# A selective scan with experts beside it: dx taken from the softplus sum in PSUM, delta's first column set by ScalarE, and the B, C and delta projections one step earlier

### What is the reference?

```python
x = L0_attn_x                                   # (1, 4096, 256)
xn = _layernorm(x, axis=-1)
# mixer, d_inner 512, 16 states:
xz = einsum('bld,ed->ble', xn, in_proj_w);  x_in, z = split(xz, 2)
x_in = silu(causal_conv4(x_in, conv_w) + conv_b)
dbc = einsum('bld,ed->ble', x_in, x_proj_w)     # delta_in (512), B (16), C (16)
delta = softplus(einsum('bld,ed->ble', delta_in, dt_proj_w) + dt_proj_b)
# per row t:  h = exp(delta * A) * h + (delta * x_in) * B;   y = sum over states of h * C + D * x_in
mix = einsum('ble,de->bld', y * silu(z), out_proj_w)
# experts: softmax gate, the two best of 8, each gelu(xn @ w1[e]) @ w2[e], weighted
out = x + mix + experts
```

### Which lines change?

VectorE adds softplus's two parts into `pj` rather than into `delta`, and multiplies dx from `pj` at once. ScalarE then copies `pj` to `delta` and frees the bank, and ScalarE also writes the constant of delta's first column, from a small tile. The two halves are done at the end of step 8 and within step 12. The B and C projection stands at step 5, the delta projections at steps 6 and 9, softplus at 8 and 11, and the addition of the output projection to the residual at the end of step 5.

```diff
-ADD_X_AT = 6
+ADD_X_AT = 5
-BC_AT = 6
-BC_COPY_AT = 7
-DELTA_AT = (7, 10)
-SOFTPLUS_AT = (9, 11)
-LOG_AT = (9, 12)
-DX_AT = (10, 12)
+BC_AT = 5
+BC_COPY_AT = 6
+DELTA_AT = (6, 9)
+SOFTPLUS_AT = (8, 11)
+LOG_AT = (8, 12)
+DELTA_COPY_AT = (9, 12)
 FIRST_AT = (14, 13)
-RESET_AT = 14
...
+        reset = sb("reset", [P, CT])
...
+            nc.gpsimd.memset(reset[:], RESET).then_inc(const_ready, 1)
...
                 ins.then_inc(first_ready, 1)
+                act.wait_ge(first_ready, J)
+                set_first(J, par)
+
+            def set_first(J, par):
+
+                nc.scalar.activation(delta[:, par, :, 0], reset[:], ACT.Copy).then_inc(decay_ready, 1)
...
+            def copy_delta(J, par, pair):
+
+                act.wait_ge(dx_ready, 2 * J + pair + 1)
+                nc.scalar.activation(delta[:, par, 2 * pair:2 * pair + 2, :].rearrange("p c t -> p (c t)"), pj[:],
+                                     ACT.Copy).then_inc(pj_free, 1)
...
                         if k in SOFTPLUS_AT:
                             softplus(J + 1, 1 - ci, SOFTPLUS_AT.index(k))
+                        if k in DELTA_COPY_AT:
+                            copy_delta(J + 1, 1 - ci, DELTA_COPY_AT.index(k))
+                        if k == FIRST_AT[ci]:
+                            first_decay(J + 1, 1 - ci)
                         if k in Z_COPY_AT:
                             copy_z(J + 1, 1 - ci, Z_COPY_AT.index(k))
-                        if k == FIRST_AT[ci]:
-                            first_decay(J + 1, 1 - ci)
...
-            def add_log(J, ci, pair):
+            def finish_delta(J, ci, pair):
 
                 dve.wait_ge(sp_log, 2 * J + pair + 1)
-                part = delta[:, ci, 2 * pair:2 * pair + 2, :].rearrange("p c t -> p (c t)")
-                nc.vector.tensor_tensor(part, part, pj[:], ALU.add).then_inc(pj_free, 1)
-
-            def make_dx(J, ci, pair):
-
-                dve.wait_ge(pj_free, pj_ahead(J, PJ_DT + pair) + 1)
                 part = slice(2 * pair, 2 * pair + 2)
-                nc.vector.tensor_tensor(dx[:, ci, part, :], delta[:, ci, part, :], xin[:, ci, part, :], ALU.mult
-                                        ).then_inc(dx_ready, 1)
-
-            def reset_first(J, ci):
-
-                wait(dve, first_ready, J)
-                dve.wait_ge(dx_ready, 2 * J + 2)
-                nc.vector.memset(delta[:, ci, :, 0:1], RESET).then_inc(decay_ready, 1)
+                nc.vector.tensor_tensor(pj[:], delta[:, ci, part, :].rearrange("p c t -> p (c t)"), pj[:], ALU.add
+                                        ).then_inc(sp_sum, 1)
+                dve.wait_ge(sp_sum, 2 * J + pair + 1)
+                nc.vector.tensor_tensor(dx[:, ci, part, :], pj[:].rearrange("p (c t) -> p c t", c=2),
+                                        xin[:, ci, part, :], ALU.mult).then_inc(dx_ready, 1)
```

More of the change, by code:

```diff
@@ L255, in mamba_moe_kernel @@
         conv_first, tap_done, xin_ready = sem("conv_first"), sem("tap_done"), sem("xin_ready")
-        sp_abs, sp_exp, sp_log, dx_ready = sem("sp_abs"), sem("sp_exp"), sem("sp_log"), sem("dx_ready")
+        sp_abs, sp_exp, sp_log, sp_sum, dx_ready = (
+            sem("sp_abs"), sem("sp_exp"), sem("sp_log"), sem("sp_sum"), sem("dx_ready"))
         z_ready = sem("z_ready")
@@ L278, in mamba_moe_kernel @@
         N_W = 7
-        N_CONST = 4
+        N_CONST = 5
         def dve_states(g, kk):
@@ L754, in _ @@
             copy_T(8)
+            copy_delta(0, 0, 0)
             copy_T(9)
             softplus(0, 0, 1)
+            copy_delta(0, 0, 1)
+            act.wait_ge(const_ready, N_CONST)
+            act.wait_ge(pj_free, pj_ahead(0, PJ_DT + 1) + 1)
+            set_first(0, 0)
             for J in range(10, 13):
@@ L1008, in _ @@
             nc.vector.tensor_scalar(a_neg[:], a_neg[:], -1.0, A_TOP, ALU.mult, ALU.min).then_inc(a_ready, 1)
-            add_log(0, 0, 0)
-            make_dx(0, 0, 0)
+            finish_delta(0, 0, 0)
             normalize(range(NT - 4, NT))
-            add_log(0, 0, 1)
-            make_dx(0, 0, 1)
-            reset_first(0, 0)
+            finish_delta(0, 0, 1)
             def body(g, first=False, last=False):
@@ L1032, in body @@
                         skip_term(g, (kk - 5) // STEPS, (kk // 4 - 1) % CT)
-                    if k == ADD_X_AT and not at_zero:
-                        add_x(J - 1)
                     if prep and k == LOG_AT[1]:
-                        add_log(J + 1, 1 - ci, 1)
+                        finish_delta(J + 1, 1 - ci, 1)
                     dve.wait_ge(scan_done, K + 1)
@@ L1062, in body @@
                         later_taps(J + 1, 1 - ci, TAPS_AT.index(k))
+                    if k == ADD_X_AT and not at_zero:
+                        add_x(J - 1)
                     if prep and k == LOG_AT[0]:
[L1064 to L1068, removed]
+                        finish_delta(J + 1, 1 - ci, 0)
             body(0, first=True)
```

### What does the profiler show before the change?

One profiled execution on the slowest core, in us unless ns is written; L12 is line 12 of the kernel. 1 busy time (PEld: TensorE's weight loads), 2 busy tenths in 40 slices (PEclk: granted clock), 3 DMA queues, 4 the chain that ended last, 5 costly groups with the idle time before them and its releaser, 6 DMA issues.

```text
span 1399.3 us, 21110 instructions
## 1 busy us (share of the span) xinstructions
PE 1189.5 (85%) x6308; PEld 1016.0 (73%) x6308; DVE 1211.5 (87%) x1364; ACT 1011.5 (72%) x2013; POOL 1145.7 (82%) x1096
## 2 busy tenths in 40 slices
PE   5695756399999989989999989989999989969877
PEld 2584545278888787878888787977888877857765
DVE  5478898788899989998999988998899989999995
ACT  1553454377897978888897978887898978866653
POOL 2234877788899989998999989988899989968875
PEclk9978878599999999999999999999999999989989
DMA  9762512834636463645546463644636463534643
GB/s 307 268 250 111 189 70 81 307 93 158 200 119 217 127 216 109 199 141 159 196 124 220 126 213 106 204 137 145 208 118 231 126 205 109 200 117 141 210 120 91
DMA packets 105551, 233.30 MB, mean 167 GB/s; under 512 B 14944, under 2 KB 62560, under 8 KB 103136
## 3 DMA queue, kind: packets, MB, share of 16 engines
q1 hardware_dynamic: 94000, 211.37, 46.3%
q0 software_dynamic: 6144, 16.79, 3.7%
q10 hardware_dynamic: 5296, 3.79, 0.9%
HBM read 190.75 MB, written 41.16 MB: 166 GB/s over the span
## 4 chain that ended last, share of the span: by engine, by line
PE 39%; DVE 32%; ACT 12%; issue 6%; POOL 5%; DMA 3%; ACTq 1%; SPq 1%; DVEq 0%; POOLq 0%
DVE hs L1028 17%; PE m L1238 14%; PE m L1250 7%; DVE prod L1048 5%; PE ysum L1194 5%; ACT hs L731 4%; PE pj L1147 4%; DVE dx L974 3%; ACT L812 2%; PE pj L1158 2%; DVE u L990 2%; POOL rows_d L504 2%; POOL u L536 2%; PE pj L1166 2%; DVE dx L948 2%
## 5 line engine op out<-in xcount | busy, mean ns | idle before, releaser
L536 POOL TENSOR_TENSOR u<-dx,bc 128x1024 f32<-128x1024 f32 (+2 forms) x256 | 576.0, 2250 | 116.8 <-DVE hs L1028 82.7
L1028 DVE TENSOR_TENSOR_SCAN hs<-hs,u 128x1024 f32<-128x1024 f32 x256 | 586.5, 2291 | 61.1 <-ACT hs L731 32.8
L731 ACT ACTIVATE hs<-delta,a_neg 128x256 f32<-128x256 f32 x1024 | 425.8, 464 | 162.0 <-DVE prod L1048 157.9
L1048 DVE TENSOR_TENSOR prod<-hs,bc 128x1024 f32<-128x1024 f32 x256 | 311.6, 1217 | 6.3 <-DMA bc<-bc_d 6.3
L1238 PEld LDWEIGHTS m<-xsT,w1s 128*128 128x128 f32 x2304 | 269.3, 193 | 10.3 <-ACT xsT L692 6.9
L1238 PE MATMUL m<-xsT,w1s 128*128 128x128 f32 x2304 | 272.0, 277 | 0.9
L1250 PE MATMUL m<-w2s,hT 128*128 x1152 | 263.8, 383 | 0.0
L560 POOL TENSOR_TENSOR half<-prod 128x512 f32<-128x512 f32 x196 | 249.3, 1272 | 0.0
L1250 PEld LDWEIGHTS m<-w2s,hT 128*128 128x128 f32 x1152 | 218.7, 192 | 29.1
L1194 PE MATMUL ysum<-prod,ident 128*128 128x256 f32 x480 | 137.3, 439 | 66.7 <-DVE gz L967 53.5
L1194 PEld LDWEIGHTS ysum<-prod,ident 128*128 128x128 f32 x480 | 105.3, 223 | 91.3 <-issue 58.5
(11 more groups left out here) (127 smaller groups left out, 1360.7 us busy)
## 6 DMA issues: line engine op xcount, KB each, us to landing
w1s<-w SPq DMA_DIRECT2D x147, 512.0 KB, 4.7
bc<-bc_d SPq DMA_DIRECT2D x128, 512.0 KB, 6.0
rows_d<-w1s SPq DMA_DIRECT2D x10, 1024.0 KB, 12.8
xs<-rows_d SPq DMA_DIRECT2D x74, 128.0 KB, 2.4
yrows_d<-xs SPq DMA_DIRECT2D x72, 128.0 KB, 4.6
w2s<-w SPq DMA_DIRECT2D x8, 1024.0 KB, 8.4
w2s<-x SPq DMA_DIRECT2D x8, 512.0 KB, 12.8
xnT_d<-w2s SPq DMA_DIRECT2D x16, 256.0 KB, 5.9
```

The source lines that it names most:

```text
L536: ins = nc.gpsimd.tensor_tensor(u[:, kk % 2, 0:states * T].rearrange("p (s t) -> p s t", s=states), dx[:, ci, c, :].unsqueeze(1).broadcast ...
L731: ins = nc.scalar.activation(hs[:, kk % 2, s * T:(s + 1) * T], delta[:, ci, c, :], ACT.Exp, scale=a_neg[:, c, SQ * q + s:SQ * q + s + 1])
L1028: nc.vector.tensor_tensor_scan(hs[:, kk % 2, :], hs[:, kk % 2, :], u[:, kk % 2, :], 0.0, ALU.mult, ALU.add).then_inc(scan_done, 1)
L1048: nc.vector.tensor_tensor(prod[:, kk % 2, :], hs[:, kk % 2, :], bc[:, 1, SQ * q:SQ * q + SQ, :].rearrange("p s t -> p (s t)"), ALU.mult).t ...
```

### How fast was the old version?

| | |
|---|---|
| time, median of 3 runs | 1400.4 us (1395.09 to 1407.48) |
| time of the profiled execution | 1401.22 us, span 1399.3 us |
| TensorE (PE) busy | 1189.5 us, 85% |
| VectorE (DVE) busy | 1211.5 us, 87% |
| ScalarE (ACT) busy | 1011.5 us, 72% |
| GpSimd (POOL) busy | 1145.7 us, 82% |
| scan, L1028 on VectorE | x256, 586.5 us |
| product with C, L1048 on VectorE | x256, 311.6 us |
| exp(delta * A), L731 on ScalarE | x1024, 425.8 us |
| table load ahead of and behind each gelu, L809 and L812 | x72 each, 1283 ns each |
| chain that ended last, by engine | PE 39%, DVE 32%, ACT 12%, issue 6%, POOL 5% |

### What was expected?

No engine alone was taken as the limit, but waits in the fixed orders. A loss of 18 us in the inner chunks less 4 us gained in the outer ones made 14 us: 1414 us, range 1372 to 1438.

### What happened to the run time?

Run time went up by 6.6%.

The changed kernel took 1494.31 us (median of 4 runs, 1493.56 to 1495.07) against 1401.14 us before: a ratio of 1.0664, 95% interval 1.0616 to 1.0712. The profiled execution had a span of 1492.7 us, 93.4 us more than before.

The account below looks back on a forecast made before the run.

Parts of the forecast that it names:

- Slower, by the moves: Inner chunks: early delta projection delays gelu, decays and softplus; VectorE waits 5 us after step 8; chance of slower 0.51.
- Part of these 5 us is slack: Inner chunks: wait partly absorbed, net loss 2.5 us in each of six odd, 0.5 in six even, 18 us.
- The gain on VectorE: dx product 0.68 us instead of 2.06, saving 2.8 us a chunk; in seven chunks a 3.5 us wait also goes.
- 4 us gained in the four outer chunks: In the four chunks outside the inner ones the change saves 4 us, set against the 18 us loss.
- The strongest rival, 1366 us: Everybody waits for VectorE; half of 44 us dx and 25 us waiting kept, moves cost nothing; no chance of its own.

### Why was the prediction right in direction and wrong in size?

**The main cause.** Moving the two delta projections one step earlier, ahead of the w1 products of steps 7 and 10, lost the overlap between TensorE and ScalarE in each of the twelve chunks that have expert blocks. The changed kernel with only those two projections put back behind the products took 1410.75 us instead of 1494.31, and its twelve inner chunks took 955.6 us, as those of the kernel before (954.7 us). The other moves cost about 21 us more: with the new arithmetic and every piece at its old place the kernel took 1389.35 us. Which of them does was not tried.

**Slower, by the moves: right.** The prediction gave "slower by over 1%" a chance of 0.51. With the moves alone, and the old arithmetic, the kernel took 1448.99 us, 47 us more than before. The prediction followed the chain projection, w1 product, gelu, decays, softplus, copy, projection by hand, and the trace of the changed kernel shows the same chain. It said that VectorE would wait 5 us for the softplus at the end of step 8 (5.21), and that the copy would end about 19 us behind the scan of step 6 (it ended 18.8 us behind it, at 761.99 us against 743.19).

**"Part of these 5 us is slack": this step failed.** From a wait of 5 us and a w1 product 5 us late, the prediction made a net loss of 2.5 us in an odd inner chunk and 0.5 us in an even one, 18 us in all. No row supported that discount, and the trace of the kernel before speaks against it. From the w1 product of step 10 in an odd inner chunk (chunk 7) on, TensorE is busy for 27.62 us without a break, almost to the chunk's end (columns: stretch, length, busy time and count of PE, PEld, DVE, ACT and POOL, granted clock, DMA share, GB/s):

```profile
717.56:745.18 27.62, 27.62 (x176) 25.55 (x177) 27.30 (x26) 23.84 (x47) 26.28 (x26) 1.00 0.61 192
```

Chunk 9 became 10.3 us longer and chunk 8 became 4.4 us longer; the twelve inner chunks lost 80.6 us, 6.7 on average, where the prediction had 1.5. The w1 product of step 10 was not 5 but 7.0 us late, counted from the scan of step 6. There was no slack behind it, and more was lost: the late product held gelu and the decays, and the scans waited for them. The odd chunks show it from the other side too: when the dx product was cheap and everything stood in its old place, TensorE was occupied from step 10 to the end of the odd chunk, and the chunk did not get shorter (80.2 us against 78.5).

**A term that was missing: TensorE's clock.** The second delta projection was put at 3.6 us; it took 5.41. TensorE had been idle 3.90 us ahead of it, and the granted clock fell to 0.50, the lower of its two levels. These 1.8 us are nearly all by which the w1 product of step 10 came later than forecast (7.0 us late instead of 5.1). In the whole kernel the delta projections were busy 25 us longer than before. It also explains part of why the two halves of the change make each other worse: with the moves alone, and no copy by ScalarE in between, TensorE waited only 2.54 us, the clock stayed at 1.00, the projection took 3.72 us in eleven of twelve chunks, and the kernel 1448.99 us.

**The gain on VectorE: sized right, credited wrongly.** The product by 0.68 us instead of 2.06 was right (0.69; 44 us less in all). The wait of 25 us for ScalarE ahead of the first column's memset did vanish with the memset. In the changed kernel neither reached the end. VectorE's scans waited 100.8 us for decays, against 32.8 before: the waiting moved to other instructions that need ScalarE. Step 14 of even chunk 8, where the memset had waited, took 7.1 us before and 7.6 after. With the new arithmetic at the old places, the kernel took 1389.35 us, a gain of 12 us; that is what dx, the memset and the copies are worth together. In the twelve inner chunks they gave 21.8 us (932.9 against 954.7), and the first scan started 8.5 us later.

**"4 us gained in the four outer chunks": wrong sign.** Chunks 0, 1 and 14 lost 4.5 us together, and the time before the first scan grew by 8.4 us. There the second delta projection waits for a copy too: 4.07 us instead of 2.71, and it then took 6.34 us instead of 3.72, at a clock of 0.50 to 0.58. That is 4.0 of the 8.4 us. Where the rest comes from stays open: in the six profiles of kernels with the same code for this stretch the first scan started at 77.3 to 81.5 us, and in the two with the old code at 73.0 and 75.7.

**The strongest rival, 1366 us, fell.** It had VectorE as what everybody waits for, half of 69 us kept, and no loss from the moves. With the moves taken away altogether the kernel took 1389.35 us: 12 us were kept, not 34. And VectorE's new wait was not what the moves cost. With the second projection back behind its w1 product the kernel took 1450.4 us; with the sum and the copy asked for a step later as well, VectorE's waits for the softplus fell from 76.1 to 11.8 us, and the kernel took 1445.24 us. The wait turned up at the scans and at a w1 product.

### What carries over to other kernels?

An "empty" step of an engine is not free room: it can be where its partner is about to wait for it, and work put there delays what the partner waits for. Before a piece is moved, name what the other engine does meanwhile, and leave long pieces that nobody needs at once behind the piece that somebody is waiting for. When a hand trace says that a shared chain becomes 5 us longer in each period, take off slack only where a row shows the idle time that would absorb it. A saving on an engine that waits for others is worth what those others allow: 44 us of VectorE's work and 25 us of its waiting gave 12 us here.

### What did the runs show of the hardware?

**In the inner chunks every wait of TensorE of 3.5 to 4.3 us was followed by matmuls at the lower clock, but the length of the wait does not decide it.** Busy time and granted clock of the changed kernel in stretches around the second delta projection, then the same in the kernel with the moves alone (columns: stretch, length, busy time and count of PE, PEld, DVE, ACT and POOL, granted clock, DMA share, GB/s):

```profile
758.00:762.00 4.00, 0.14 (x2) 0.00 (x0) 2.03 (x3) 3.94 (x10) 0.81 (x1) 1.00 0.05 19
762.00:763.00 1.00, 0.96 (x3) 0.82 (x4) 1.00 (x1) 0.54 (x2) 0.00 (x0) 0.77 0.00 0
763.00:764.00 1.00, 1.00 (x4) 0.79 (x3) 0.96 (x3) 0.00 (x0) 0.36 (x1) 0.50 0.54 167
764.00:765.00 1.00, 1.00 (x4) 0.82 (x3) 1.00 (x2) 0.08 (x1) 1.00 (x1) 0.50 0.71 223
765.00:766.00 1.00, 1.00 (x4) 0.76 (x4) 1.00 (x1) 1.00 (x3) 1.00 (x2) 0.52 0.01 3
766.00:768.00 2.00, 2.00 (x12) 1.79 (x11) 1.97 (x3) 1.87 (x3) 2.00 (x3) 1.00 0.00 0
```

```profile
819.00:822.00 3.00, 0.85 (x5) 0.48 (x4) 0.36 (x1) 2.94 (x8) 1.52 (x3) 1.00 0.14 53
822.00:826.00 4.00, 3.61 (x17) 3.20 (x18) 3.97 (x5) 1.85 (x6) 1.38 (x1) 1.00 0.28 88
```

Behind an idle time of 3.90 us the clock fell from 1.00 (2.4 GHz) to 0.50 (1.2 GHz) and stayed there until about 766 us, although TensorE was at work; the projection took 5.41 us. Behind 2.54 us of idle time the clock stayed at 1.00 here. The length of the last wait does not decide it alone. When only the first delta projection was put back, the w1 product of step 12 took 5.47 us instead of 3.73 behind a wait of only 2.00 us, in each odd inner chunk, with a granted clock of 0.60 (second row):

```profile
745.00:747.40 2.40, 0.42 (x2) 0.01 (x1) 2.02 (x2) 2.34 (x7) 2.40 (x4) 1.00 0.75 267
747.40:750.00 2.60, 2.58 (x14) 2.59 (x15) 2.57 (x5) 2.58 (x7) 2.60 (x2) 0.60 0.00 0
```

In the changed kernel the same product behind 1.99 us was slow in only two of the six odd inner chunks. The other way round, in chunk 0 of the kernel before, sixteen matmuls behind 3.89 us of idle time ran at full speed, at a granted clock of 1.00:

```profile
138.74 3.69 PE L1194 MATMUL ysum<-prod,ident 128*128 128x256 f32 x16 [3.89 <-DVE gz L967]
```

What makes the difference was not tried. With the first projection early and the second put back, the w1 product of step 10 came behind 4.02 us of idle time (3.52 with the sum and the copy late too), and it took at least 5.46 us instead of 3.73 in all twelve inner chunks of both kernels. The Trainium skill, "TensorE: Matmul & The Clock Gate", section "What's actually happening", says that the default state is the throttled one and that activity releases it, with 1.2 and 2.4 GHz as the two levels; the trace agrees, with 0.50 and 1.00 in these rows.

**The dx product was slow because it came while GpSimd worked.** The kernel before, VectorE and then GpSimd, in chunk 8:

```profile
798.86 3.56 DVE L948 TENSOR_TENSOR dx<-delta,xin 128x512 f32<-128x512 f32 x1
```

```profile
798.82 2.37 POOL L536 TENSOR_TENSOR u<-dx,bc 128x1024 f32<-128x1024 f32 x1
```

The VectorE product, both of whose inputs were in SBUF, started 0.04 us behind a GpSimd product u and ended 1.23 us behind the end of it. The 32 of them fall into groups by that alone: twelve started within 0.04 us of the start of such a u and took 3.56 to 3.60 us; twelve started 1.6 us into one and took 1.27 to 1.30; one started 0.07 us into one and took 2.85; the seven that met no u took 0.68 to 0.70. With one input in PSUM the 32 products of the changed kernel took 0.69 us each, the 16 that met a u as well. The Trainium skill, "SBUF — State Buffer", section "SBUF: two separate sides", describes a port pair that such a VectorE operation and a GpSimd one can only hold in turn, for the whole instruction; these rows agree in that all 25 products that met a u were slow. Why the one shown ended 1.23 us behind the u, and not 0.68, stays open.
